# TensorE's turn in three blocks, and the expert bias moved from a matmul to VectorE

## The chip, the cores and the metric

One core of one Trainium2 chip runs the kernel as one program. The metric is the device time of one execution in microseconds, as the median of several runs: 759.63 us before the change (three runs, 759.25 to 761.01).

## What is computed

A graph-attention layer and a mixture-of-experts layer, each behind a layer norm and with a residual, on x of 128 x 128 x 128 float32 (128 graphs of 128 nodes with 128 features, 16384 tokens in all). Cut to the second layer, which the change is about:

```python
xf = layernorm(x).reshape(-1, 128)
H = gelu(xf @ W1 + b1)                       # 128 -> 512
probs = softmax(H @ Wg + bg)                 # 8 experts
assign = argmax(probs)
for e in range(8):
    y = H @ Wd[e] + bd[e]                    # 512 -> 128
    out += where(assign == e, probs[:, e] * y, 0)
x = x + out
```

Only the expert with the greatest probability is used for a token, times that probability.

## The kernel before, in words

The kernel has two parts. The first takes 32 groups of four graphs (512 tokens) through attention, the first layer of the experts and the gate. It gives each token an expert and writes its row to a scratch tensor in HBM, sorted by expert. A row has 132 numbers: 128 features, then the probability, the token's number, mean and reciprocal deviation for the norm. A table then says for every tile of 128 rows where it starts (`row_tab`) and which expert it has (`wd_tab`).

The second part takes those tiles in groups of four: 136 tiles, `NQ` = 34 groups. Each engine has its own stream of instructions, written out by hand in "slots": slot t of an engine works at group t - 1, t - 2 and so on, each step with its own lag. `slots` (L33) writes the first eight slots out, then a loop of four slots a round (24 in all), then the rest. Between engines there are only semaphores: `after` (L53) waits until another engine's count has reached a group. An instruction that waits holds what stands behind it on its engine.

The steps for a group, by engine, before the change:

- SyncE: `load_rows` (L335) reads a tile's row number into a register and starts a DMA of the four tiles into `crow`. It waits until the group four earlier has been combined (`c_out`), which frees the buffer.
- VectorE: `c_norm` (L1203) makes the normed rows `xn`; `c_lo` (L1217) makes the low part of the transposed rows, once ScalarE has made the high part; `c_out` (L1227) copies the tokens' numbers and combines `y * prob + row`, four SCALAR_TENSOR_TENSOR at L1236, into `cout`.
- TensorE: `c_xT` (L658) transposes the four tiles into PSUM bank 0; `c_hid` (L668) makes one of four chunks of 128 hidden features for all 512 tokens with three float32r matmuls (high x high, low weights x high, high x low; L573 to L575); `c_y` (L687) makes one tile's expert output: a bias matmul of three bfloat16 rows (L697), which starts the sum, and four float32 matmuls of 128 columns (L700). The expert of a tile is read into registers by `c_experts` (L679).
- ScalarE: `c_gelu` (L845) takes a chunk from PSUM to SBUF with its GELU (L852); `c_hi` (L836) makes the high part of the transposed rows (L843), between the second and the third chunk.
- GpSimd: `send_out` (L444) sends the four tiles to their tokens' places in the output by indirect DMAs (L455).

TensorE's slot alternates: a chunk of one group, a tile's experts of the group before it, and so on, with the transposes of a third group in the middle. Two PSUM banks take the chunks in turn, so a chunk waits for the GELU of the chunk two earlier. The bias is held as three bfloat16 parts in `bd3`, split by seven small VectorE steps in the last slots of the first part (L885 to L905).

Of the kernel before, what the change touches and what calls it, by code (L numbers as in the profile page):

```python
# [7 lines left out]
BF16 = mybir.dt.bfloat16  # L8
# [6 lines left out]
P = 128  # L15
TPG = 4
# [48 lines left out]
def build(nc, x, adj, g_w, g_a1, g_a2, g_a12, g_w1, g_w2, f_w1, f_b1, f_wg, f_bg, f_wd, f_bd, rows, out):  # L65
# [15 lines left out]
    with ctx:  # L81
        def sb(name, shape, dt=F32):
            return ctx.enter_context(nc.sbuf_tensor(name, shape, dt))

        def sem(name):
            return ctx.enter_context(nc.semaphore(name))
# [12 lines left out]
        wg = sb("wg", [P, NCH, QUAD])  # L99
        bg = sb("bg", [P, NE])  # L100
        wd = sb("wd", [P, NE * NCH * C])
        bd = sb("bd", [3, NE * C])
        bd_rest = sb("bd_rest", [3, NE * C])
        bd_hi, bd_mid = sb("bd_hi", [3, NE * C], BF16), sb("bd_mid", [3, NE * C], BF16)
        bd_low, bd_some = sb("bd_low", [3, NE * C], BF16), sb("bd_some", [3, NE * C], BF16)
        bd3 = sb("bd3", [3, NE * C], BF16)
        ident = sb("ident", [P, P])
        ones_row = sb("ones_row", [1, P])
        before = sb("before", [P, P], BF16)
# [89 lines left out]
        ps = ctx.enter_context(nc.psum_tensor("ps", [P, 8, 512], F32))  # L199
        B_TR, B_G, B_L, B_F2, B_SM, B_H, B_HID = 0, 1, 2, 3, 4, 5, 6  # L200
        B_Y = 2
        HID_BANK = (B_HID, B_HID + 1, B_F2, B_HID)

        F2_IN = 3
# [6 lines left out]
        def bank(b):  # L211
            return ps[:, b, :].rearrange("p (t c) -> p t c", t=TPG)

        gat_loaded, w_loaded, bd_loaded, wd_loaded = (sem(n) for n in ("gat_loaded", "w_loaded", "bd_loaded", "wd_loaded"))
        w1_parts, bd_parts = sem("w1_parts"), sem("bd_parts")
        ident_ok = sem("ident_ok")
        consts = sem("consts")
        setup_pe, setup_dve = sem("setup_pe"), sem("setup_dve")
# [14 lines left out]
        row_tab_ok, wd_tab_ok = sem("row_tab_ok"), sem("wd_tab_ok")  # L233
        rows_in = [sem(f"rows_in{i}") for i in range(RING)]
        out_sent = [sem(f"out_sent{i}") for i in range(2)]
        C_ = {n: sem("c_" + n) for n in ["xn", "xT_ps", "x_hi", "x_lo", "hid_ps", "hid", "y_ps", "out", "turn", "ids"]}

        def hold(eng, *waits):

# [51 lines left out]
        def _(sp):  # L291
            def load_weights(n):

                if n == 0:
                    for dst, src in ((w_sb[:], g_w), (a12_sb[:], g_a12), (a_sb[:, 0:1], g_a1), (a_sb[:, 1:2], g_a2),
                                     (w2v[:, 0:C], g_w2), (bg[0:1, :], f_bg.rearrange("(o e) -> o e", o=1))):
                        sp.dma_start(dst, src, allow_slow_non_contiguous=True).then_inc(gat_loaded, 16)
                if n == 1:
                    sp.wait_ge(consts, 23)
                    for dst, src in ((w1g[:], g_w1), (w1f[:], f_w1), (b1f[:], f_b1.rearrange("(h p) -> p h", p=P)),  # L300
                                     (wg[:, :, 0:NE], f_wg.rearrange("(h p) e -> p h e", p=P))):
                        sp.dma_start(dst, src, allow_slow_non_contiguous=True).then_inc(w_loaded, 16)
                if n == 3:
                    for k in range(3):
                        sp.dma_start(bd[k:k + 1, :], f_bd.rearrange("(o e) c -> o (e c)", o=1)).then_inc(bd_loaded, 16)
                    sp.dma_start(wd[:].rearrange("p (e h c) -> p e h c", e=NE, h=NCH),
                                 f_wd.rearrange("e (h p) c -> p e h c", p=P)).then_inc(wd_loaded, 16)

# [155 lines left out]
        def _(pe):  # L464
# [203 lines left out]
            def c_hid(t, h):  # L668
                q = back(t, 2, NQ)
                if q is None:  # L670
                    return
                after(pe, C_["x_hi"], q)
                after(pe, C_["x_lo"], q)
                n = q.n * NCH + h - 1
                if not (isinstance(n, int) and n <= 0):
                    pe.wait_ge(C_["hid"], n)
                hidden(h, ps[:, B_HID + h % 2, :], cx_hi[:, q.two], cx_lo[:, q.two]).then_inc(C_["hid_ps"], 1)

            def c_experts(t):  # L679

# [6 lines left out]
            def c_y(t, experts, b):  # L687

                q = back(t, 3, NQ)
                if q is None:  # L690
                    return
                w = experts[b]
                if isinstance(q.n, int) and q.n == 0:
                    pe.wait_ge(bd_parts, 7)
                after(pe, C_["hid"], q, 0, NCH)
                after(pe, C_["out"], q, 2)
                nc.tensor.matmul(bank(B_Y + q.two)[:, b, :], ones_bf[0:3, :], bd3[:, bass.ds(w * C, C)],  # L697
                                 start=True, stop=False)
                for h in range(NCH):
                    m = nc.tensor.matmul(bank(B_Y + q.two)[:, b, :], chT[:, q.two, h, b * P:(b + 1) * P],  # L700
                                         wd[:, bass.ds(w * (NCH * C) + h * C, C)], start=False,
                                         stop=(h == NCH - 1))
                m.then_inc(C_["y_ps"], 1)

            def slot_c(t):
                experts = c_experts(t)
                c_hid(t, 0)
                c_y(t, experts, 0)
                c_hid(t, 1)
                c_y(t, experts, 1)  # L710
                c_xT(t)
                c_hid(t, 2)
                c_y(t, experts, 2)
                c_hid(t, 3)
                c_y(t, experts, 3)

            slots(pe, slot_c, NQ, DEPTH2, PEEL2)

# [1 line left out]
        def _(act):  # L720
# [124 lines left out]
            def c_gelu(t, chunks):  # L845
                q = back(t, 2, NQ)
                if q is None:
                    return
                after(act, C_["y_ps"], q, 2, TPG)
                for h in chunks:  # L850
                    act.wait_ge(C_["hid_ps"], q.n * NCH + (h + 1))
                    nc.scalar.activation(chT[:, q.two, h, :], ps[:, B_HID + h % 2, :], ACT.Gelu,  # L852
                                         bias=b1f[:, h:h + 1]).then_inc(C_["hid"], 1)

            def slot_c(t):
# [7 lines left out]
        def _(dve):  # L863
# [14 lines left out]
            def split_w1():  # L878
# [2 lines left out]
                V.tensor_copy(w1_hi[:], w1f[:]).then_inc(w1_parts, 1)  # L881
                dve.wait_ge(w1_parts, 1)
                V.tensor_tensor(w1_lo[:], w1f[:], w1_hi[:].bitcast(F32), ALU.subtract).then_inc(w1_parts, 1)

            def split_bias_high():  # L885

                dve.wait_ge(ident_ok, 2)
                dve.wait_ge(bd_loaded, 16 * 3)
                V.tensor_copy(bd_hi[:], bd[:]).then_inc(bd_parts, 1)
                dve.wait_ge(bd_parts, 1)  # L890
                V.tensor_tensor(bd_rest[:], bd[:], bd_hi[:], ALU.subtract).then_inc(bd_parts, 1)
                V.tensor_scalar(bd_some[:], bd_hi[:], ident[0:3, 0:1], None, ALU.mult).then_inc(bd_parts, 1)
                dve.wait_ge(bd_parts, 2)
                V.tensor_copy(bd_mid[:], bd_rest[:]).then_inc(bd_parts, 1)

            def split_bias_low():
                dve.wait_ge(bd_parts, 4)
                V.tensor_tensor(bd_low[:], bd_rest[:], bd_mid[:], ALU.subtract).then_inc(bd_parts, 1)
                V.scalar_tensor_tensor(bd_some[:], bd_mid[:], ident[0:3, 1:2], bd_some[:], ALU.mult,
                                       ALU.add).then_inc(bd_parts, 1)  # L900

            def split_bias_last():
                dve.wait_ge(bd_parts, 6)
                V.scalar_tensor_tensor(bd3[:], bd_low[:], ident[0:3, 2:3], bd_some[:], ALU.mult,
                                       ALU.add).then_inc(bd_parts, 1)  # L905

            def x_ready(g):
                if isinstance(g.n, int):
# [216 lines left out]
            def slot(t):  # L1125
# [20 lines left out]
                d_probs_n(t)  # L1146
                d_xlo(t)

                draining = isinstance(t.n, int) and t.n >= NG + 4
                if draining:  # L1150
                    (split_bias_high, split_bias_last, lambda: None)[t.n - NG - 4]()
                d_f2(t)
                d_stats2(t)
                d_leaky(t)
# [11 lines left out]
                d_gate(t, 4)  # L1166
                d_gate(t, 5)
                d_gate(t, 6)
                if draining and t.n == NG + 4:
                    split_bias_low()  # L1170

            slots(dve, slot, NG, DEPTH1, PEEL1)

# [43 lines left out]
            def c_lo(t):  # L1217
                q = back(t, 1, NQ)
                if q is None:
# [4 lines left out]
                V.tensor_tensor(cx_lo[:, q.two], ps[:, B_TR, :], cx_hi[:, q.two].bitcast(F32),  # L1224
                                ALU.subtract).then_inc(C_["x_lo"], 1)

            def c_out(t):  # L1227
                q = back(t, 3, NQ)
                if q is None:
                    return  # L1230
                plain(dve, landed(out_sent[q.two], q, TPG, RING))
                plain(dve, of(C_["turn"], q, RING))
                V.tensor_copy(ctok[:, q.ring], crow[:, q.ring, :, TOKEN].bitcast(I32)).then_inc(C_["ids"], 1)
                after(dve, C_["y_ps"], q, 0, TPG)
                for b in range(TPG):
                    m = V.scalar_tensor_tensor(cout[:, q.ring, b, :], bank(B_Y + q.two)[:, b, :],  # L1236
                                               crow[:, q.ring, b, PROB:PROB + 1], crow[:, q.ring, b, 0:C],
                                               ALU.mult, ALU.add)
                m.then_inc(C_["out"], 1)

            def slot_c(t):
                c_norm(t)
                c_lo(t)
                c_out(t)

# [24 lines left out]
```

## Time and profile before

| what | us |
|---|---|
| median of three runs | 759.63 (759.25 to 761.01) |
| the profiled execution: span from first to last instruction | 760.99; of the three runs, 761.01 is the one it goes with |
| first part, about | 0 to 461 |
| second part, with its first transposes at 467 | 461 to 761 |
| TensorE busy | 666.4 (88%) |
| VectorE busy | 485.0 (64%) |
| ScalarE busy | 470.2 (62%) |
| GpSimd busy | 451.2 (59%) |

A timeline row gives start, duration, engine, line, operation, tiles and count; a float32 matmul shows as two passes, so the four of an expert tile are eight. The ends of matmuls are modelled and overlap, so what a matmul costs is read from one start to the next. The chain of waits follows the work that ended last back from its end; its pieces lie end to end, and its clock for TensorE runs some 0.25 us behind the rows' starts. PEq or PEldq marks what TensorE's instruction stream does itself (registers, branches, semaphores).

### The profile page before, as it was taken

What the parts mean: (1) busy time and instruction counts of PE and PEld (TensorE: products, weight loads), DVE (VectorE), ACT (ScalarE), POOL (GpSimd) and SP (SyncE); (2) the same over time, 40 slices, a digit from 0 to 9 for tenths busy, and PEclk for the clock granted to TensorE, in tenths of its full rate; (3) what the DMA queues carried; (4) which work ended last, traced back from release to release, by engine and by line L of the source; (5) the groups of instructions that cost most, each with busy time, mean ns of one, the idle gap of its engine ahead of it and who ended that gap; (6) DMA issues with size and microseconds to landing.
All of it is one profiled execution on the core that took longest, in us unless ns stands there. A gap on an engine that the chain in (4) does not pass through costs nothing.

```text
span 761.0 us, 18090 instructions
## 1 busy us (share of the span) xinstructions
PE 666.4 (88%) x4594; PEld 513.9 (68%) x4595; DVE 485.0 (64%) x2043; ACT 470.2 (62%) x972; POOL 451.2 (59%) x692
## 2 busy tenths in 40 slices
PE   3799899889888988988898643999999999999995
PEld 2577777667666766766676432777777777777774
DVE  4799999788988888897888583333433333333331
ACT  1589899789788887987888632444334434444340
POOL 4145677877777777877776561255455455455445
PEclk9999999999999999999999865999999999999998
DMA  4511212121211212121110013122222222222210
GB/s 129 153 57 44 75 54 79 50 71 57 63 62 45 77 45 76 49 73 52 60 39 23 22 51 75 33 70 69 58 64 72 60 61 69 60 60 69 64 46 28
DMA packets 66164, 46.82 MB, mean 62 GB/s; under 512 B 9131, under 2 KB 60843, under 8 KB 66121
## 3 DMA queue, kind: packets, MB, share of 16 engines
q1 hardware_dynamic: 56488, 28.64, 14.2%
q0 software_dynamic: 8480, 17.13, 7.0%
q10 hardware_dynamic: 1152, 0.54, 0.3%
q8 instruction: 20, 0.33, 0.2%
q14 instruction: 24, 0.19, 0.1%
HBM read 28.62 MB, written 18.17 MB: 61 GB/s over the span
## 4 chain that ended last, share of the span: by engine, by line
PE 40%; POOL 21%; issue 21%; DVE 9%; ACT 1%; POOLq 1%; DMA 1%; SPq 0%; DVEq 0%; ACTq 0%
PE ps L700 18%; POOL rows L428 12%; PE ps L573 5%; PE ps L574 5%; PE ps L575 5%; POOL rowb L395 3%; PE ps L697 3%; DVE fn L939 2%; PE ps L665 2%; DVE xn L1041 2%; POOL rstd L395 2%; POOL ve L393 2%; POOL spare L248 1%; DVE pr L1001 1%; POOL out L455 1%
## 5 line engine op out<-in xcount | busy, mean ns | idle before, releaser
L852 ACT ACTIVATE hT<-ps,b1f 128x512 f32<-128x512 f32 x136 | 93.4, 687 | 131.2 <-PE ps L575 128.3
L455 POOL DMA_INDIRECT out<-xb,desti x136 | 132.5, 974 | 50.4 <-issue 50.4
L428 POOL DMA_INDIRECT rows<-rowb,desti x128 | 133.7, 1044 | 43.4 <-issue 35.8
L700 PE MATMUL ps<-wd,hT 128*128 x1088 | 157.5, 288 | 0.0
L700 PEld LDWEIGHTS ps<-wd,hT 128*128 128x128 f32 x1088 | 131.6, 191 | 9.0
L573 PE MATMUL ps<-xT_hi,w_hi 128*128 128x512 f32 x264 | 124.5, 472 | 5.2 <-ACT xT_hi L792 2.9
L574 PE MATMUL ps<-xT_hi,w_lo 128*128 128x512 f32 x264 | 107.7, 408 | 0.0
L575 PE MATMUL ps<-xT_lo,w_hi 128*128 128x512 f32 x264 | 106.8, 405 | 0.0
L1236 DVE SCALAR_TENSOR_TENSOR xb<-ps,rowb 128x128 f32<-128x128 f32 x136 | 38.3, 345 | 86.2 <-PE ps L700 86.2
L1224 DVE TENSOR_TENSOR xT_lo<-ps,xT_hi 128x512 fp32r<-128x512 f32 x34 | 23.5, 692 | 100.6 <-PE ps L575 70.5
L405 POOL TENSOR_TENSOR rowb<-ex,rr 128x512 f32<-128x512 f32 x32 | 45.8, 1430 | 69.2 <-DVE ex L1014 40.6
L801 ACT ACTIVATE hT<-ps,b1f 128x512 f32<-128x512 f32 x128 | 82.5, 690 | 4.2 <-PE ps L575 3.7
L452 POOL TENSOR_TENSOR turn<-half 1x1 f32<-1x1 f32 x34 | 6.8, 200 | 108.4 <-DVE xb L1236 108.3
L573 PEld LDWEIGHTS ps<-xT_hi,w_hi 128*128 128x128 f32 x264 | 51.9, 197 | 16.5 <-issue 6.0
L575 PEld LDWEIGHTS ps<-xT_lo,w_hi 128*128 128x128 f32 x264 | 51.5, 195 | 12.5
L763 ACT ACTIVATE relu<-ps,vcol 128x128 f32<-128x128 f32 x128 | 36.5, 368 | 32.7 <-PE ps L526 32.1
L1041 DVE TENSOR_SCALAR xn<-rowb 128x128 f32<-128x128 f32 x128 | 35.7, 343 | 32.9 <-POOL rowb L395 32.9
L574 PEld LDWEIGHTS ps<-xT_hi,w_lo 128*128 128x128 f32 x264 | 52.2, 198 | 3.3 <-issue 0.2
L843 ACT CAST xT_hi<-ps 128x512 fp32r<-128x512 f32 x34 | 19.9, 585 | 50.9 <-PE ps L665 50.9
L552 PE MATMUL ps<-w1g,fT 128*128 128x128 f32 x256 | 50.1, 278 | 0.0
L553 PE MATMUL ps<-f,pT 128*128 128x128 f32 x256 | 50.0, 277 | 0.0
L775 ACT ACTIVATE pr<-lg,nmax 128x128 f32<-128x128 f32 x128 | 49.4, 389 | 0.0
(159 smaller groups left out, 1482.9 us busy)
## 6 DMA issues: line engine op xcount, KB each, us to landing
rowb<-rows SPq DMA_DIRECT2D x132, 66.0 KB
xb<-x SPq DMA_DIRECT2D x32, 256.0 KB, 2.9
adjb<-adj SPq DMA_DIRECT2D x32, 256.0 KB, 3.2
out<-xb,desti POOLq DMA_INDIRECT x136, 2.3
rows<-rowb,desti POOLq DMA_INDIRECT x128, 2.4
rows<-padrow ACTq DMA_DIRECT2D x4, 66.0 KB, 2.1
rows<-padrow SPq DMA_DIRECT2D x4, 66.0 KB, 2.0
rowb<-rows ACTq DMA_DIRECT2D x4, 66.0 KB
```

What stands on the lines that cost most here:

```text
L428: nc.gpsimd.indirect_dma_start(rows[:, :], bass.IndirectOffsetOnAxis(desti[:, g.ring, b:b + 1], 0), rowb[:, g.ring, b, :], None, bounds_ch ...
L455: nc.gpsimd.indirect_dma_start(out_rows[:, :], bass.IndirectOffsetOnAxis(ctok[:, q.ring, b:b + 1], 0), cout[:, q.ring, b, :], None, bounds ...
L552: nc.tensor.matmul(bank(B_H)[:, b, :], fT[:, g.ring, b * P:(b + 1) * P], w1g[:], start=True, stop=False)
L553: m = nc.tensor.matmul(bank(B_H)[:, b, :], pT[:, g.two, b * P:(b + 1) * P], f2[:, g.ring, b, :], start=False, stop=True)
L573: nc.tensor.matmul(acc, w_hi, hi, start=True, stop=False)
L574: nc.tensor.matmul(acc, w_lo, hi, start=False, stop=False)
L575: return nc.tensor.matmul(acc, w_hi, lo, start=False, stop=True)
L700: m = nc.tensor.matmul(bank(B_Y + q.two)[:, b, :], chT[:, q.two, h, b * P:(b + 1) * P], wd[:, bass.ds(w * (NCH * C) + h * C, C)], start=False,
L775: nc.scalar.activation(pr[:, g.two, b, :], lg[:, g.two, b, :], ACT.Exp, bias=nmax[:, g.two, b:b + 1], accum_out=psumr[:, g.two, b:b + 1]). ...
L801: nc.scalar.activation(hT[:, g.two, h, :], ps[:, HID_BANK[h], :], ACT.Gelu, bias=b1f[:, h:h + 1]).then_inc(S["hid_ok"], 1)
L852: nc.scalar.activation(chT[:, q.two, h, :], ps[:, B_HID + h % 2, :], ACT.Gelu, bias=b1f[:, h:h + 1]).then_inc(C_["hid"], 1)
L1041: m = V.tensor_scalar(xn2[:, g.two, b, :], rowb[:, g.ring, b, 0:C], rowb[:, g.ring, b, MEAN:MEAN + 1], rowb[:, g.ring, b, RSTD:RSTD + 1], ...
```

## The change

TensorE's slot is three blocks: all four chunks of one group, then the transposes, then the sixteen expert matmuls. The chunks have four PSUM banks (4 to 7), so a chunk waits for the GELU of the same chunk a group earlier. The bias matmul and the splitting of the bias go. The bias is loaded to all 128 partitions (`bd_all`), and a new VectorE step `c_base` writes `bias * prob + row` into `cout` before the experts' output is there; `c_out` then adds `y * prob` to that. VectorE so reads the experts' numbers into registers of its own, and the wait for the earlier sends of `cout` moves from `c_out` to `c_base`.

```diff
-        bd = sb("bd", [3, NE * C])
...
-        bd3 = sb("bd3", [3, NE * C], BF16)
+        bd_all = sb("bd_all", [P, NE * C])
...
-                    for k in range(3):
-                        sp.dma_start(bd[k:k + 1, :], f_bd.rearrange("(o e) c -> o (e c)", o=1)).then_inc(bd_loaded, 16)
+                    sp.dma_start(bd_all[:], f_bd.rearrange("(o e) c -> o (e c)", o=1).to_broadcast([P, NE * C])
+                                 ).then_inc(bd_loaded, 16)
...
-                n = q.n * NCH + h - 1
+                n = q.n * NCH + h - (NCH - 1)
...
-                hidden(h, ps[:, B_HID + h % 2, :], cx_hi[:, q.two], cx_lo[:, q.two]).then_inc(C_["hid_ps"], 1)
+                hidden(h, ps[:, C_HID + h, :], cx_hi[:, q.two], cx_lo[:, q.two]).then_inc(C_["hid_ps"], 1)
...
-                nc.tensor.matmul(bank(B_Y + q.two)[:, b, :], ones_bf[0:3, :], bd3[:, bass.ds(w * C, C)],
-                                 start=True, stop=False)
...
             def slot_c(t):
                 experts = c_experts(t)
-                c_hid(t, 0)
-                c_y(t, experts, 0)
-                c_hid(t, 1)
-                c_y(t, experts, 1)
+                for h in range(NCH):
+                    c_hid(t, h)
                 c_xT(t)
-                c_hid(t, 2)
-                c_y(t, experts, 2)
-                c_hid(t, 3)
-                c_y(t, experts, 3)
+                for b in range(TPG):
+                    c_y(t, experts, b)
...
+            def c_base(t):
+
+                q = back(t, 2, NQ)
...
+                plain(dve, landed(out_sent[q.two], q, TPG, RING))
+                experts = nc.values_load_multi_w_load_instructions(
+                    wd_tab[0:1, bass.ds(q.n * TPG, TPG)], [mybir.EngineType.DVE], min_val=0, max_val=NE - 1)[1]
+                for b in range(TPG):
+                    m = V.scalar_tensor_tensor(cout[:, q.ring, b, :], bd_all[:, bass.ds(experts[b] * C, C)],
+                                               crow[:, q.ring, b, PROB:PROB + 1], crow[:, q.ring, b, 0:C],
+                                               ALU.mult, ALU.add)
+                m.then_inc(C_["base"], 1)
...
             def slot_c(t):
                 c_norm(t)
+                c_base(t)
                 c_lo(t)
                 c_out(t)
```

On TensorE, in the loop of the second part, from the transposes to the first expert matmul. Before (`xn` is the normed rows, `xT_hi` and `xT_lo` their transposed parts, `w_hi` and `w_lo` the first layer's weights, `wd` the experts', `hT` the chunks; ISA is register work):

```order
L665 MATMUL ps<-ident,xn 128x128 [waits c_x_lo,c_xn]
L665 MATMUL ps<-ident,xn 128x128 x3
L676 REGISTER_ALU [waits c_x_lo,c_x_hi]
L573 MATMUL ps<-xT_hi,w_hi 128x512 [waits c_hid]
L574 MATMUL ps<-xT_hi,w_lo 128x512
L575 MATMUL ps<-xT_lo,w_hi 128x512
L697 ISA [waits c_out,c_hid]
L697 MATMUL ps<-bd,ones_bf 128x128
L700 ISA
L700 MATMUL ps<-wd,hT 128x128
```

The same place of the changed kernel (its own line numbers):

```order
L570 MATMUL ps<-xT_hi,w_hi 128x512 [waits c_hid,c_x_lo,c_x_hi]
L571 MATMUL ps<-xT_hi,w_lo 128x512
L572 MATMUL ps<-xT_lo,w_hi 128x512
L62 REGISTER_ALU
L662 MATMUL ps<-ident,xn 128x128 [waits c_x_lo,c_xn]
L662 MATMUL ps<-ident,xn 128x128 x3
L693 ISA [waits c_out,c_hid]
L693 MATMUL ps<-wd,hT 128x128
```

The wait for `xn` stands behind all twelve chunk matmuls now, and behind it come sixteen expert matmuls in a row, with no bias matmul ahead of each four.

On VectorE, one slot of the same loop before (`desti` is the tokens' numbers, `xb` is `cout`, `rowb` the loaded rows):

```order
L1213 TENSOR_SCALAR xn<-rowb 128x128 [waits c_xT_ps,rows_in2]
L1213 TENSOR_SCALAR xn<-rowb 128x128 x3
L62 REGISTER_ALU
L62 REGISTER_ALU [waits c_x_hi,c_xT_ps]
L1224 TENSOR_TENSOR xT_lo<-ps,xT_hi 128x512 [waits c_hid_ps]
```

And of the changed kernel:

```order
L1175 TENSOR_SCALAR xn<-rowb 128x128 [waits c_xT_ps,rows_in1]
L1175 TENSOR_SCALAR xn<-rowb 128x128 x3
L251 REGISTER_ALU
L1198 ISA [waits out_sent0]
L1198 TENSOR_LOAD wd_tab
L1198 ISA x8
L1201 ISA
L1201 SCALAR_TENSOR_TENSOR xb<-bd_all,rowb 128x128
```

Between `xn` and the low part stand a wait for the sends, a load of four registers and four SCALAR_TENSOR_TENSOR.

## Rows read from the trace of the kernel before

**Rows 1.** The page, busy us, share of the span and instructions of each engine:
```profile
PE 666.4 (88%) x4594; PEld 513.9 (68%) x4595; DVE 485.0 (64%) x2043; ACT 470.2 (62%) x972; POOL 451.2 (59%) x692
```
**Rows 2.** The chain of waits, 600 to 617 us: start us, us, what:
```profile
603.00 0.44 PE ps L665 x4
603.44 0.23 PE ps L573
603.67 0.24 PE ps L574
603.91 0.23 PE ps L575
604.14 0.16 PE ps L697
604.29 1.09 PE ps L700 x8
...
611.22 0.44 PE ps L665 x4
```
**Rows 3.** The timeline of TensorE in the first part: start, us, engine line op:
```profile
302.49 0.39 PE L573 MATMUL ps<-xT_hi,w_hi 128*128 128x512 f32 x1
...
303.18 1.02 PE L497 MATMUL ps<-fT,pair 128*128 128x512 f32 x2
...
305.88 0.38 PE L552 MATMUL ps<-w1g,fT 128*128 128x128 f32 x2
...
306.55 0.28 PE L553 MATMUL ps<-f,pT 128*128 128x128 f32 x1
```
**Rows 4.** TensorE's stream by lines: ns min/median/max, first and last start us, forms:
```profile
L684 PEldq FUSED_REGOPS  x5: 42/146/151, 604.6 to 605.9; - x5
...
L676 PEldq FUSED_REGOPS  x1: 47/47/47, 606.3 to 606.3; - x1
...
L700 PEldq FUSED_REGOPS  x4: 46/46/51, 607.0 to 607.4; - x4
...
L38 PEldq ALU_OP  x1: 32/32/32, 612.8 to 612.8; - x1
...
L38 PEldq FUSED_REGOPS  x1: 78/78/78, 613.2 to 613.2; - x1
```
**Rows 5.** The timeline of VectorE, 604 to 610 us:
```profile
604.26 0.69 DVE L1224 TENSOR_TENSOR xT_lo<-ps,xT_hi 128x512 fp32r<-128x512 f32 x1 [2.96 <-PE ps L575]
...
607.37 1.13 DVE L1236 SCALAR_TENSOR_TENSOR xb<-ps,rowb 128x128 f32<-128x128 f32 x4 [2.34 <-PE ps L700]
...
608.41 1.15 DVE L1213 TENSOR_SCALAR xn<-rowb 128x128 f32<-128x128 f32 x4
```
**Rows 6.** The timeline of GpSimd, one group's sends:
```profile
608.58 0.21 POOL L452 TENSOR_TENSOR turn<-half 1x1 f32<-1x1 f32 x1 [2.60 <-DVE xb L1236]
...
613.13 0.97 POOL L455 DMA_INDIRECT out<-xb,desti  x1 [0.30 <-issue]
```
**Rows 7.** VectorE beside GpSimd: line L1001 over the span, then timeline rows:
```profile
L1001 DVE TENSOR_TENSOR pr<-pr,rsum x32: 691/1705/1785, 26.8 to 413.4; 128x512 f32<-128x512 f32 x32
...
391.22 1.26 POOL L405 TENSOR_TENSOR rowb<-ex,rr 128x512 f32<-128x512 f32 x1 [1.63 <-DVE rr L1012]
391.27 1.76 DVE L1001 TENSOR_TENSOR pr<-pr,rsum 128x512 f32<-128x512 f32 x1
...
454.79 2.00 POOL L428 DMA_INDIRECT rows<-rowb,desti  x1 [0.17 <-issue]
```
**Rows 8.** The load of the experts' weights (L306), and the bias split's last step:
```profile
DMA to landing us min/median/max: 10.2/10.2/10.2
...
447.02 1.27 DVE L904 SCALAR_TENSOR_TENSOR bd<-bd_low,ident,bd_some 3x1024 bf16<-3x1024 bf16 x1
```
**Rows 9.** The timeline of TensorE, beginning and end of the steady turns:
```profile
483.78 0.48 PE L573 MATMUL ps<-xT_hi,w_hi 128*128 128x512 f32 x1
...
746.57 0.22 PE L697 MATMUL ps<-bd,ones_bf 3*128 x1
```

More of the change, by code:

```diff
@@ L101, in build @@
         wd = sb("wd", [P, NE * NCH * C])
-        bd = sb("bd", [3, NE * C])
-        bd_rest = sb("bd_rest", [3, NE * C])
-        bd_hi, bd_mid = sb("bd_hi", [3, NE * C], BF16), sb("bd_mid", [3, NE * C], BF16)
-        bd_low, bd_some = sb("bd_low", [3, NE * C], BF16), sb("bd_some", [3, NE * C], BF16)
-        bd3 = sb("bd3", [3, NE * C], BF16)
+        bd_all = sb("bd_all", [P, NE * C])
         ident = sb("ident", [P, P])
@@ L201, in build @@
         B_Y = 2
+        C_HID = 4
         HID_BANK = (B_HID, B_HID + 1, B_F2, B_HID)
@@ L214, in build @@
         gat_loaded, w_loaded, bd_loaded, wd_loaded = (sem(n) for n in ("gat_loaded", "w_loaded", "bd_loaded", "wd_loaded"))
-        w1_parts, bd_parts = sem("w1_parts"), sem("bd_parts")
+        w1_parts = sem("w1_parts")
         ident_ok = sem("ident_ok")
@@ L235, in build @@
         out_sent = [sem(f"out_sent{i}") for i in range(2)]
-        C_ = {n: sem("c_" + n) for n in ["xn", "xT_ps", "x_hi", "x_lo", "hid_ps", "hid", "y_ps", "out", "turn", "ids"]}
+        C_ = {n: sem("c_" + n) for n in ["xn", "xT_ps", "x_hi", "x_lo", "hid_ps", "hid", "y_ps", "base", "out", "turn", "ids"]}
         def hold(eng, *waits):
@@ L692, in c_y @@
                 w = experts[b]
-                if isinstance(q.n, int) and q.n == 0:
-                    pe.wait_ge(bd_parts, 7)
                 after(pe, C_["hid"], q, 0, NCH)
                 after(pe, C_["out"], q, 2)
-                nc.tensor.matmul(bank(B_Y + q.two)[:, b, :], ones_bf[0:3, :], bd3[:, bass.ds(w * C, C)],
-                                 start=True, stop=False)
                 for h in range(NCH):
                     m = nc.tensor.matmul(bank(B_Y + q.two)[:, b, :], chT[:, q.two, h, b * P:(b + 1) * P],
-                                         wd[:, bass.ds(w * (NCH * C) + h * C, C)], start=False,
+                                         wd[:, bass.ds(w * (NCH * C) + h * C, C)], start=(h == 0),
                                          stop=(h == NCH - 1))
@@ L851, in c_gelu @@
                     act.wait_ge(C_["hid_ps"], q.n * NCH + (h + 1))
-                    nc.scalar.activation(chT[:, q.two, h, :], ps[:, B_HID + h % 2, :], ACT.Gelu,
+                    nc.scalar.activation(chT[:, q.two, h, :], ps[:, C_HID + h, :], ACT.Gelu,
                                          bias=b1f[:, h:h + 1]).then_inc(C_["hid"], 1)
@@ L883, in split_w1 @@
                 V.tensor_tensor(w1_lo[:], w1f[:], w1_hi[:].bitcast(F32), ALU.subtract).then_inc(w1_parts, 1)
[L885 to L905, printed above, removed]
             def x_ready(g):
@@ L1147, in slot @@
                 d_xlo(t)
-                draining = isinstance(t.n, int) and t.n >= NG + 4
-                if draining:
-                    (split_bias_high, split_bias_last, lambda: None)[t.n - NG - 4]()
                 d_f2(t)
@@ L1168, in slot @@
                 d_gate(t, 6)
-                if draining and t.n == NG + 4:
-                    split_bias_low()
             slots(dve, slot, NG, DEPTH1, PEEL1)
@@ L1225, in c_lo @@
                                 ALU.subtract).then_inc(C_["x_lo"], 1)
+            def c_base(t):
+                q = back(t, 2, NQ)
+                if q is None:
+                    return
+                if isinstance(q.n, int) and q.n == 0:
+                    dve.wait_ge(bd_loaded, 16)
+                    dve.wait_ge(wd_tab_ok, 1)
+                plain(dve, landed(out_sent[q.two], q, TPG, RING))
[6 more added lines that the diff above has]
+                m.then_inc(C_["base"], 1)
             def c_out(t):
@@ L1230, in c_out @@
                     return
-                plain(dve, landed(out_sent[q.two], q, TPG, RING))
                 plain(dve, of(C_["turn"], q, RING))
@@ L1234, in c_out @@
                 after(dve, C_["y_ps"], q, 0, TPG)
+                after(dve, C_["base"], q)
                 for b in range(TPG):
                     m = V.scalar_tensor_tensor(cout[:, q.ring, b, :], bank(B_Y + q.two)[:, b, :],
-                                               crow[:, q.ring, b, PROB:PROB + 1], crow[:, q.ring, b, 0:C],
+                                               crow[:, q.ring, b, PROB:PROB + 1], cout[:, q.ring, b, :],
                                                ALU.mult, ALU.add)
```

## The prediction

> **What bounds the kernel now.** I read the page's busy times first: TensorE 88%, every other engine under 65% [rows 1]. Busy matmul time alone doesn't prove a bound, since matmuls overlap, so next comes the chain of waits in a steady stretch of the second part. There every piece is TensorE's, each beginning where the one before ends [rows 2]: four transposes 0.44 us, then per tile of 128 tokens three chunk matmuls 0.23 + 0.24 + 0.23, the bias matmul 0.16 and the eight passes of four expert matmuls 1.09. Such a tile takes 1.95 us, and from one set of transposes to the next (603.00 to 611.22) a turn takes 8.22 us = 4 x 1.95 + 0.44. So the second part is TensorE's order, back to back, and a change of that order is worth what it takes from the 8.22 us.
>
> **What the new order costs on TensorE.** How fast the same work goes in blocks is seen in the first part, where two chunks stand behind each other and sixteen full float32 passes too [rows 3]. Two L573 to L575 runs: the second goes from 302.49 to 303.18, 0.69 us; I use 0.70, the sum in [rows 2]. Float32 matmuls of 128 columns: from 305.88 to 306.55 three of them, 0.223 each. Four would be 0.89; behind a bias matmul four take 1.09. So the bias matmul costs its own 0.16 and 0.20 more in the run behind it: 0.36 a tile, 1.43 a turn. The new turn is 4 x 0.70 + 0.44 + 16 x 0.223 = 6.81 us. The first part shows no gap from chunks to a float32 matmul (305.88 follows three float32r matmuls), so I price the two block borders at nothing; the bound above is the price of one border of today, 0.36.
>
> **The register loads.** Each turn TensorE's instruction stream loads four expert numbers. It goes from the load's first row at 604.6 to the next chunk's at 606.3, 1.7 us, then sends expert matmuls at 0.13 apart (607.0 to 607.4) [rows 4]. Today that is hidden, since the stream is ahead of the array. In the new order it stands at the transposes until `xn` is there. `xn` is written at 608.41 + 1.15 = 609.56 [rows 5]; the turn before ended on the chain at 604.29 + 1.09 + 1.95 = 607.33, so it comes 2.23 us into the turn. Four chunks cover 2.80, so the transposes themselves don't wait. But behind them the stream still has sixteen matmuls (2.1), about 0.1 of waits a tile (0.4), the load (1.7) and the next chunk's waits (0.2): 2.23 + 4.4 = 6.6 us, and 0.1 to 0.2 until the array has it, against 6.81. That leaves nothing to spare, and at each fourth turn a branch of 0.4 (612.8 to 613.2) comes on top [rows 4]. Bounds: 0 (all hidden, as today) and 1.7 (nothing hidden). I take 0.25 a turn, nearest to the row that shows it hidden, for one branch in four and a little each time: 7.06 us.
>
> **The other engines.** VectorE runs today 1.13 (`c_out`), 1.15 (`xn`) and 0.69 (the low part) a turn [rows 5], and the ids' small copy. `c_base` adds four SCALAR_TENSOR_TENSOR, at `c_out`'s 1.13 for four, and four register loads on its own stream, priced as TensorE's 1.7 if nothing runs beside them: 4.2 us of work, at most 5.9, under 7.06. It stands behind `xn`, so TensorE's transposes don't wait for it; the low part comes behind it at about 4.9 us into the turn (at most 6.6), still before the next chunks. The new wait for `out_sent` in `c_base` is for a group sent about a turn and a half earlier. ScalarE, busy 62% of the span [rows 1], keeps its five operations a turn; its high-part copy now waits for later transposes with two GELUs queued behind it, and the four banks let the chunks go on meanwhile. GpSimd's sends go from 608.58 to 613.13 + 0.97, 5.5 us [rows 6]. The four row loads have, as today, a turn between the `out` that releases them and their `xn`, now 1.2 us less; today `xn` begins right behind `c_out` and waits for none [rows 5].
>
> **VectorE against GpSimd.** `c_base` reads two tensors of SBUF, unlike `c_out`, whose first is in PSUM. In this trace a TENSOR_TENSOR of that kind took 1.76 us beside a GpSimd TENSOR_TENSOR and 0.69 at its fastest, and a send took 2.00 instead of 0.97 while VectorE had the TENSOR_TENSOR of its tables [rows 7]. So I let `c_base` push GpSimd's sends back by its whole 1.1: 6.6, just under the turn. The lower price is 0, the higher is a rival below. The Trainium skill ("SBUF — State Buffer", "SBUF: two separate sides") speaks against this part: a VectorE operation with two SBUF inputs and a GpSimd operation that reads SBUF take a shared pair of ports in turn, "the other fully blocks". The two slowed rows agree with that; by it GpSimd would stay within the turn, or, if sends also hold up `c_base`, the time is that of rival 3.
>
> **Ends.** Loading the bias to 128 partitions is 0.5 MB ahead of the experts' 2.1 MB, which took 10.2 us to land [rows 8]: up to 2.5 us for the x tile queued behind them, 0 if that has slack; I take 1.5. The bias split goes from VectorE's drain; of its last step, 1.27 us right before the routing of the last group [rows 8], I count 0.6, the rest waits for TensorE anyway. Net +0.9. In the fill the second transposes come behind four chunks instead of two, 1.4 us later, and the turn behind it, the first with expert tiles, is 1.4 us shorter as the others are: together nothing.
>
> **The sum.** From 483.78 to 746.57 [rows 9] there are 32 turns, 262.8 us. New: 31 x 7.06 + one without transposes 6.4 = 225.3. The tail behind 746.57 is GpSimd's two last groups of sends, unchanged. So -37.5 + 0.9 = -36.6. The profiled execution's span is 761.0, and it is the slowest of the three runs (761.01, 1.4 above the median 759.63). From its span the sum gives 724.4, as a median **723.0 us**. Limits of this case: 0 to 0.5 us a turn for the loads, 715 to 731.
>
> **Rivals.**
> 1. No gap at all: the stream stays ahead as today, a turn is 6.81, 7.8 us less than my sum: 715. For it: no row today shows a stall at the load. Against: the new wait for `xn` is later in the turn. With no start delay, 713.
> 2. Only the bias matmul's own time goes: the 0.20 in the run behind it isn't its doing but that of leaving the chunks. A turn is 8.22 - 4 x 0.16 = 7.58 and 32 turns give 20.5: 740. For it: the 0.20 is seen only at that place. Against: [rows 3], the passes behind chunks.
> 3. VectorE becomes the bound: every one of the four `c_base` operations waits for a send in progress, 0.97 each. VectorE's turn is 1.13 + 1.15 + 4 x (0.28 + 0.97) + 0.69 = 8.0 us and 0.1 for the ids; 31 turns save 0.1 each, 1.5 in the last: about 756. From more than 0.97 per operation it turns slower. For it: the 1.76. Against: a send is not the TENSOR_TENSOR that did that.
> 4. Slower: the register load is not hidden. If the stream can be only a few matmuls ahead, it ends the sixteen expert matmuls at the array's own pace and only then loads: 6.81 + 1.7 = 8.51, 0.29 more a turn, 769 us with the start. It decides from 1.41 us unhidden a turn. For it: sixteen matmuls now stand in one run before the load. Against: today the load begins at 604.6, when a whole run and a chunk are still to be worked.
> That the change doesn't do what it says is not a case: the order of instructions shows the blocks and no bias matmul.
>
> **Chances.** Forecast (715 to 731) 0.56, rival 1 0.20, rival 2 0.10, rival 3 0.08, rival 4 0.06. The range takes in the forecast and rivals 1 and 2, 713 to 741, and leaves 0.14 out. About 0.2% (1.5 us) is what a measurement of this kernel can tell from no change. Faster: the first four less a little of rival 3, 0.93; within it: 0.02, from rivals 3 and 4; slower: 0.05.
>
> **What would show it.** Right: the chain of waits in the second part still all TensorE's, a turn of 6.8 to 7.3 us from transposes to transposes, expert passes of 0.223 a matmul across tile borders, no idle between chunks and transposes, and small gaps before the first chunk of a turn, most at each fourth. Wrong: pieces of VectorE or GpSimd on that chain, `c_base` rows well over 0.35 us, transposes that wait for `xn`, sends over 1.0 us so that GpSimd never idles, or a turn over 7.6 us.

## The result, and the profile after

The changed kernel takes 720.34 us (median of four runs, 719.4 to 722.0) against 759.92 of the kernel before beside it: a ratio of 0.948, 95% interval 0.946 to 0.950. Forecast were 723.0, from 713 to 741. The profiled execution of it has a span of 720.2 and a time of 722.0.

The page, busy us by engine; it answers to [rows 1]:

```profile
PE 620.5 (86%) x4458; PEld 510.0 (71%) x4459; DVE 516.1 (72%) x2173; ACT 462.9 (64%) x972; POOL 451.1 (63%) x692
```

TensorE has 136 instructions less (the bias matmuls) and is busy 45.9 us less; VectorE has 31.1 us more. The chain of waits in the second part, which answers to [rows 2] (start us, us, what):

```profile
577.40 0.44 PE ps L662 x4
577.83 3.57 PE ps L693 x32
581.41 0.31 PE ps L570
...
584.30 0.44 PE ps L662 x4
...
591.12 0.44 PE ps L662 x4
...
595.13 0.34 issue
```

Every piece is still TensorE's, except the last (`issue`: the profile shows nothing that the array waits for). The sixteen expert matmuls (32 passes) take 3.57 us, 0.223 each, across the tiles' borders. Turns, from transposes to transposes, are 6.90 (577.40 to 584.30) and 6.82 (584.30 to 591.12); at 595.13 the array waits for its own instruction stream, as the experiment on the register loads shows. The timeline of TensorE gives the limits of the stretches, which answers to [rows 9] (start, us, engine line op, idle before and releaser):

```profile
466.73 1.08 PE L662 MATMUL ps<-ident,xn 128*128 128x128 f32 x4 [17.11 <-DVE xn L1175]
...
476.59 0.48 PE L570 MATMUL ps<-xT_hi,w_hi 128*128 128x512 f32 x1 [1.52 <-ACT xT_hi L832]
...
479.48 0.60 PE L662 MATMUL ps<-ident,xn 128*128 128x128 f32 x4
...
483.40 0.48 PE L570 MATMUL ps<-xT_hi,w_hi 128*128 128x512 f32 x1
...
695.38 0.60 PE L662 MATMUL ps<-ident,xn 128*128 128x128 f32 x4
...
702.18 7.31 PE L693 MATMUL ps<-wd,hT 128*128 x64
```

The last row holds two groups' experts, so the last group's begin at 702.18 + 3.57 = 705.75, as before's did at 746.57. In the table the fill is the stretch in which the first groups come in, until every turn has all its work, and the tail is what follows the start of the last group's experts.

| stretch | before | after | difference | forecast |
|---|---|---|---|---|
| to the second part's first transposes | 467.17 | 466.73 | -0.4 | +0.9 |
| fill, to the first full turn | 16.61 | 16.67 | +0.1 | 0 |
| 32 turns | 262.79 | 222.35 | -40.4 | -37.5 |
| tail | 14.4 | 14.4 | 0 | 0 |
| span | 761.0 | 720.2 | -40.8 | -36.6 |

VectorE and GpSimd in such a turn (timeline), then all sends of the second part, before and after (one line's instructions: ns min/median/max, first and last start):

```profile
576.75 1.13 DVE L1201 SCALAR_TENSOR_TENSOR xb<-bd_all,rowb 128x128 f32<-128x128 f32 x4
...
576.57 0.99 POOL L452 DMA_INDIRECT out<-xb,desti  x1 [0.50 <-issue]
```
```profile
L455 POOL DMA_INDIRECT out<-xb,desti x136: 966/972/991, 486.0 to 757.6; - x136
```
```profile
L452 POOL DMA_INDIRECT out<-xb,desti x136: 966/972/1122, 485.6 to 716.9; - x136
```

`c_base` takes 1.13 us, as `c_out` does, and runs from 576.75 to 577.88 beside a send that takes 0.99. A send takes 972 ns at the median, before and after; the longest 1122 instead of 991.

### The profile page after: what moved, and what is told of

The parts are those of the page before. It is cut to its first block, busy times and chain, and to the rows that moved or that the text cites. A ratio compares the mean times of both kernels' runs of the same rounds, so it can differ in the third digit from the quotient of the medians.

```text
span 720.2 us, 18264 instructions
## 1 busy us (share of the span) xinstructions
PE 620.5 (86%) x4458; PEld 510.0 (71%) x4459; DVE 516.1 (72%) x2173; ACT 462.9 (64%) x972; POOL 451.1 (63%) x692
## 4 chain that ended last, share of the span: by engine, by line
PE 35%; POOL 23%; issue 22%; DVE 9%; ACT 1%; POOLq 1%; DMA 1%; SPq 0%; DVEq 0%; ACTq 0%
PE ps L693 15%; POOL rows L425 12%; PE ps L570 6%; PE ps L572 5%; PE ps L571 5%; POOL rowb L392 3%; DVE fn L906 2%; PE ps L662 2%; POOL rstd L392 2%; DVE xn L1008 2%; POOL ve L390 2%; POOL spare L245 2%; POOL out L452 1%; DVE pr L968 1%; DVE ex L981 1%
## 5 line engine op out<-in xcount | busy, mean ns | idle before, releaser
L425 POOL DMA_INDIRECT rows<-rowb,desti x128 | 132.1, 1032 | 43.8 <-issue 35.9
L841 ACT ACTIVATE hT<-ps,b1f 128x512 f32<-128x512 f32 x136 | 89.9, 691 | 88.6 <-PE ps L572 88.2
L693 PE MATMUL ps<-wd,hT 128*128 x1088 | 126.9, 275 | 0.0
L693 PEld LDWEIGHTS ps<-wd,hT 128*128 128x128 f32 x1088 | 124.2, 192 | 0.1
L570 PE MATMUL ps<-xT_hi,w_hi 128*128 128x512 f32 x264 | 116.2, 440 | 8.4 <-ACT xT_hi L781 2.9
L1215 DVE SCALAR_TENSOR_TENSOR xb<-ps,rowb,xb 128x128 f32<-128x128 f32 x136 | 38.3, 344 | 73.5 <-PE ps L693 73.5
L790 ACT ACTIVATE hT<-ps,b1f 128x512 f32<-128x512 f32 x128 | 82.4, 690 | 3.8 <-PE ps L572 3.3
L752 ACT ACTIVATE relu<-ps,vcol 128x128 f32<-128x128 f32 x128 | 36.6, 368 | 33.9 <-PE ps L523 33.5
L523 PE MATMUL ps<-fT,gT 128*128 128x128 f32 x256 | 46.5, 303 | 0.0
```

The costliest lines, as they stand in the source:

```text
L425: nc.gpsimd.indirect_dma_start(rows[:, :], bass.IndirectOffsetOnAxis(desti[:, g.ring, b:b + 1], 0), rowb[:, g.ring, b, :], None, bounds_ch ...
L570: nc.tensor.matmul(acc, w_hi, hi, start=True, stop=False)
L790: nc.scalar.activation(hT[:, g.two, h, :], ps[:, HID_BANK[h], :], ACT.Gelu, bias=b1f[:, h:h + 1]).then_inc(S["hid_ok"], 1)
L841: nc.scalar.activation(chT[:, q.two, h, :], ps[:, C_HID + h, :], ACT.Gelu, bias=b1f[:, h:h + 1]).then_inc(C_["hid"], 1)
```

## The experiments

My theory after the result: all of the gain is the bias matmul's, and the blocks bring nothing of their own; what the forecast missed is the size of the stall at the register loads. The rivals were those of the forecast, that the blocks give back the 0.20 behind a bias matmul (its second), that VectorE and GpSimd hold each other up (its third). All ten runs, with the kernel before beside each at 759.9 to 760.6. "Turn" is the mean of 31 turns in the profiled execution, from the third transposes of the second part to the last (479.48 to 695.38 above); "first" is the start of the first transposes.

| kernel | median us | ratio to before, 95% | turn | first |
|---|---|---|---|---|
| before | 759.92 | | 8.22 | 467.2 |
| after | 720.34 | 0.948 (0.946 to 0.950) | 6.96 | 466.7 |
| bias_only | 712.94 | 0.937 (0.935 to 0.939) | 6.81 | 465.9 |
| bias_only_2, the same again | 714.49 | 0.940 (0.938 to 0.942) | 6.82 | 465.2 |
| blocks_only | 763.62 | 1.004 (1.003 to 1.005) | 8.29 | 465.5 |
| full_rows | 731.65 | 0.962 (0.960 to 0.964) | 7.33 | 463.6 |
| bias_f32 | 797.65 | 1.049 (1.046 to 1.051) | 9.28 | 465.0 |
| early_load | 715.60 | 0.941 (0.940 to 0.943) | 6.81 | 464.3 |
| inter_unrolled | 713.75 | 0.938 (0.937 to 0.940) | 6.79 | 465.5 |
| two_banks | 729.53 | 0.959 (0.957 to 0.961) | 7.27 | 464.2 |
| double_base | 718.36 | 0.945 (0.943 to 0.948) | 6.96 | 463.9 |
| inter_late | 713.26 | 0.938 (0.937 to 0.940) | 6.81 | 465.8 |

**The bias alone** (bias_only: the changed kernel with before's order and two banks).

```diff
-                for h in range(NCH):
-                    c_hid(t, h)
+                c_hid(t, 0)
+                c_y(t, experts, 0)
+                c_hid(t, 1)
+                c_y(t, experts, 1)
                 c_xT(t)
-                for b in range(TPG):
-                    c_y(t, experts, b)
+                c_hid(t, 2)
+                c_y(t, experts, 2)
+                c_hid(t, 3)
+                c_y(t, experts, 3)
```

> The order of before (a chunk, a tile's experts, in turn; two banks), but the bias on VectorE and no bias matmul. Theory (all of the gain is the bias matmul's, 0.36 a tile, its own 0.16 and 0.20 around it; a change from chunks to float32 matmuls is free, one back costs at most 0.09): a turn is 2.80 + 0.44 + 3.49 + 4 x 0.09 = 7.1 us at most, 6.8 at least, no stall for the register loads: 716 to 725 us, the same as the whole change within 0.7%. Rival (the blocks give the 0.20 back, the bias matmul costs only its own 0.16): 7.58 a turn, about 740.

It takes 712.94 us, less than the bottom of what I expected. It is 7 us (1.0%) less than the whole change, where I expected the same within 0.7%. Its chain of waits:

```profile
579.98 0.44 PE ps L662 x4
581.11 0.89 PE ps L693 x8
...
586.77 0.44 PE ps L662 x4
...
590.38 0.46 PE ps L570
```

Eight passes between chunks take 0.89 (1.09 behind a bias matmul), and a turn is 6.79: borders between chunks and expert matmuls cost nothing either way. At the loop's branch (590.38) one chunk matmul appears 0.23 longer. So the rival falls: the 0.20 goes with the bias matmul, without blocks.

**The blocks alone** (blocks_only: before with the blocks and four banks, bias matmul and split kept).

```diff
-                c_hid(t, 0)
-                c_y(t, experts, 0)
...
+                for h in range(NCH):
+                    c_hid(t, h)
                 c_xT(t)
...
+                for b in range(TPG):
+                    c_y(t, experts, b)
```

> Three blocks and four banks, but the bias matmul and its split kept as before. Theory: the bias matmul costs 0.36 wherever it stands among float32 matmuls, so a turn is 6.82 + 4 x 0.36 = 8.24, with the small stall of the whole change at most 8.4: 759 to 766 us, no gain. Rival (the blocks take the 0.20 away): 7.46 to 7.6 a turn, 736 to 745.

763.62, inside the theory's range, and 3.6 us slower than before. Its chain:

```profile
586.47 0.16 PE ps L698
586.62 1.09 PE ps L701 x8
587.71 0.16 PE ps L698
```

In a block too a tile takes 0.16 + 1.09. Both parts of the 1.43 us a turn are the bias matmul's, wherever it stands.

**What of the bias matmul costs it.** Two kernels. In full_rows, before's bias matmul reads 128 rows (125 of them zeros, which GpSimd writes once at the start) instead of three:

```diff
-        bd3 = sb("bd3", [3, NE * C], BF16)
+        bd3 = sb("bd3", [P, NE * C], BF16)
...
-                nc.tensor.matmul(bank(B_Y + q.two)[:, b, :], ones_bf[0:3, :], bd3[:, bass.ds(w * C, C)],
+                nc.tensor.matmul(bank(B_Y + q.two)[:, b, :], ones_bf[:], bd3[:, bass.ds(w * C, C)],
```

> The kernel before with one thing changed: the bias matmul reads all 128 partitions (the three bias rows and 125 rows of zeros, 128 rows of ones) instead of three. Theory (the 0.36 is the price of few rows: the weights of a matmul with another number of rows are not loaded while the matmul before it runs, neither on the way in nor on the way back): the bias matmul costs what a bfloat16 matmul of 128 rows and columns costs in the first part, 0.06, and at most 0.06 in the float32 matmul behind it: a turn of 6.85 + 4 x (0.06 to 0.12) = 7.1 to 7.3, 719 to 729 us. Rival (it is the change of type, or the start of a sum, whatever the rows): still 0.36 a tile, 758 to 762.

In bias_f32, the whole change with the bias back in a matmul, float32 and of one row:

```diff
+                nc.tensor.matmul(bank(B_Y + q.two)[:, b, :], ones_row[0:1, :], bd_all[0:1, bass.ds(w * C, C)],
+                                 start=True, stop=False)
...
-                c_base(t)
```

> The whole change, but the bias back on TensorE, as one float32 matmul of one row of ones instead of three bfloat16 rows, and no c_base. Theory (of the 0.36 only a part is a fifth matmul; the rest is the change to bfloat16 and back): a fifth float32 matmul costs what the other four do, 0.22, a turn is 6.82 + 4 x 0.22 = 7.7, 743 to 748 us. Rival (any fifth matmul that begins a tile costs 0.36, whatever its type): 8.24, 759 to 766.

full_rows takes 731.65: 28.9 us won from before by zeros, though 2.7 above my range; bias_f32 takes 797.65, which neither side of its expectation has. Their chains, full_rows first:

```profile
573.75 0.07 PE ps L698
573.82 0.95 PE ps L701 x8
```
```profile
579.87 0.41 PE ps L694 x2
580.28 1.09 PE ps L697 x8
```

With 128 rows the bias costs 0.07 and 0.06 in the run behind (0.95 against 0.89), 0.13 in place of 0.36. One float32 row costs 0.41 for its two passes and again 0.20 behind: 0.61. So the rows are most of the price, and the type isn't what makes it dear. The rows of weight loads (PEld) and matmuls (PE) agree. Before, then full_rows, then bias_only, at the border from a chunk to the next matmul:

```profile
603.75 0.39 PE L575 MATMUL ps<-xT_lo,w_hi 128*128 128x512 f32 x1
604.06 0.09 PEld L697 LDWEIGHTS ps<-bd,ones_bf 3*128 3x128 bf16 x1 [0.36 <-issue]
604.07 0.23 PE L697 MATMUL ps<-bd,ones_bf 3*128 x1
604.22 0.30 PEld L700 LDWEIGHTS ps<-wd,hT 128*128 128x128 f32 x2
604.22 0.49 PE L700 MATMUL ps<-wd,hT 128*128 x2
```
```profile
584.11 0.39 PE L576 MATMUL ps<-xT_lo,w_hi 128*128 128x512 f32 x1
584.34 0.10 PEld L698 LDWEIGHTS ps<-bd,ones_bf 128*128 128x128 bf16 x1 [0.27 <-issue]
584.34 0.20 PEld L701 LDWEIGHTS ps<-wd,hT 128*128 128x128 f32 x1
584.41 0.33 PE L701 MATMUL ps<-wd,hT 128*128 x1
```
```profile
582.31 0.39 PE L572 MATMUL ps<-xT_lo,w_hi 128*128 128x512 f32 x1
582.31 0.42 PEld L693 LDWEIGHTS ps<-wd,hT 128*128 128x128 f32 x2
582.54 0.27 PE L693 MATMUL ps<-wd,hT 128*128 x1
```

In bias_only the experts' weights begin to load with the chunk matmul ahead of them (582.31), 0.23 before their own matmul. With three rows the bias's weights load only 0.31 after that chunk matmul began, and the experts' weights (604.22) 0.16 later, with no lead on their matmul. With 128 rows they load beside the bias matmul, 0.07 ahead. That loads go ahead only between matmuls of as many rows is my reading of these rows, and not all of them bear it out: with 128 rows the bias's own weights (584.34) have no lead on their matmul either. The prices are shown; why the rows matter is not. The Trainium skill ("TensorE: Matmul & The Clock Gate", "Why this matters for your kernels") says of few rows that a single matmul of 32 takes the "same time as K=128". The two bias matmuls' own records agree, 0.23 us for three rows and for 128 (their ends are modelled). But by the starts, the one of three rows costs 0.36 us with what it does to the run behind it and the one of 128 costs 0.13; a matmul of 32 rows stands in no run here.

**The register loads** (early_load: the changed kernel, one line moved).

```diff
-                experts = c_experts(t)
                 for h in range(NCH):
                     c_hid(t, h)
+                experts = c_experts(t)
                 c_xT(t)
```

> The whole change with TensorE's load of the four expert numbers moved from the head of the turn to behind the chunks, ahead of the wait for xn. Theory (the 0.45 to 0.62 that each fourth turn is longer is the load, pushed out by the sixteen expert matmuls ahead of it and the loop's branch): every turn 6.82, 31 x 0.145 less, 715 to 717 us. Rival (the branch alone, by its jump): each fourth turn stays 7.3 to 7.4, 719 to 721.

715.60, as the theory has it. TensorE's stream by line (ns min/median/max, first and last start), first in the changed kernel, in a turn that ends with the branch, then here, in a turn that begins behind one:

```profile
L693 PEldq FUSED_REGOPS  x16: 46/46/56, 590.7 to 593.0; - x16
...
L38 PEldq COMPARE_BRANCH  x1: 215/215/215, 593.2 to 593.2; - x1
...
L681 PEldq TENSOR_LOAD <-wd_tab x1: 338/338/338, 593.6 to 593.6; - x1
...
L673 PEldq FUSED_REGOPS  x1: 51/51/51, 595.4 to 595.4; - x1
```
```profile
L681 PEldq TENSOR_LOAD <-wd_tab x1: 329/329/329, 589.2 to 589.2; - x1
...
L693 PEldq FUSED_REGOPS  x16: 46/46/51, 592.1 to 594.4; - x16
...
L673 PEldq FUSED_REGOPS  x1: 42/42/42, 594.6 to 594.6; - x1
```

In the changed kernel the stream sends sixteen matmuls, takes the branch, loads and reaches the next chunk at 595.4; the array was done at 595.13 by the chain above. In early_load the load stands in the time in which the stream waits for `xn` anyway, and the next chunk comes at 594.6, 1.9 us before the array is free (593.00 + 3.57 on its chain). Behind the branch itself the first chunk stands in the stream at 588.3, and the array is free at 589.76. Its turns are 6.80 to 6.82, the branch's too. So with the load out of the way the branch does not stall. Load and branch together cost 0.45 to 0.62 in each fourth turn of the changed kernel. The load alone costs 0 to 0.13 in the others, but 0.25 and 0.44 in two turns of the loop's first round; why more there wasn't tried.

**The branch in before's order** (inter_unrolled: bias_only, TensorE's slots written out).

```diff
-            slots(pe, slot_c, NQ, DEPTH2, PEEL2)
+            slots(pe, slot_c, NQ, DEPTH2, PEEL2 + 5 * RING)
```

> The order of before with the bias on VectorE, as in the first experiment, and TensorE's second part written out but for one round of its loop (28 slots instead of 8). Theory (the 0.23 by which each fourth turn is still longer there is the loop's branch, behind which the stream has to catch up): the turns of 7.02 become 6.79, 5 x 0.23 less, about 711 to 712 us. Rival (what is late there is not the branch's): no change, 713; or straight code is fetched more slowly: over 714.

Its turns are all 6.78 or 6.79, so the longer ones do go; over 31 turns that is 0.8 us in place of my 1.2. In the time, 713.75 against 712.94 and 714.49, it can't be seen. In the size of the effect the expectation missed.

**The banks** (two_banks: the changed kernel with the two chunk banks of before, in `c_hid` and in the GELU).

```diff
-                n = q.n * NCH + h - (NCH - 1)
+                n = q.n * NCH + h - 1
...
-                hidden(h, ps[:, C_HID + h, :], cx_hi[:, q.two], cx_lo[:, q.two]).then_inc(C_["hid_ps"], 1)
+                hidden(h, ps[:, B_HID + h % 2, :], cx_hi[:, q.two], cx_lo[:, q.two]).then_inc(C_["hid_ps"], 1)
```

> The whole change but with the two chunk banks of before. Theory (with the chunks in a row a GELU of 0.69 is longer than the chunk it stands beside, so the third chunk waits for the first GELU): 0.3 us a turn at the third chunk, perhaps 0.6 with what then comes late in the stream: 728 to 740 us. Rival (ScalarE keeps up): 720 to 722.

729.53. Its chain goes through ScalarE:

```profile
576.32 0.24 PE ps L572
...
576.58 0.70 ACT hT L841
...
577.32 0.50 PE ps L570
```

The third chunk waits for the first GELU, 0.3 us a turn. In before's order two banks cost nothing. So the four banks are needed by the blocks, and pay only for them.

**VectorE's room** (double_base: `c_base`'s four operations done first into `lg`, a buffer of the first part, then as they are).

```diff
                 for b in range(TPG):
+                    V.scalar_tensor_tensor(lg[:, q.two, b, :], bd_all[:, bass.ds(experts[b] * C, C)],
+                                           crow[:, q.ring, b, PROB:PROB + 1], crow[:, q.ring, b, 0:C],
+                                           ALU.mult, ALU.add)
+                for b in range(TPG):
                     m = V.scalar_tensor_tensor(cout[:, q.ring, b, :], bd_all[:, bass.ds(experts[b] * C, C)],
```

> The whole change with c_base's four operations done twice, the first time into a buffer that nobody reads. Theory (c_base and GpSimd's sends do not hold each other up here, and VectorE has 1.1 us a turn to spare): sends stay at 0.98, c_base at 0.28 an operation, 719 to 723 us. Rival (the port pair is shared: each such operation keeps a send waiting or waits for one): sends over 1.1, turns 0.3 to 1.1 longer, 730 to 755.

718.36, with the same turn as the changed kernel, 6.96, to 0.01. Its span is 3.4 us shorter (716.8 against 720.2): 2.9 of that stand ahead of the first transposes and 0.5 in the fill. So 1.1 us more a turn on VectorE costs nothing. The sends are not at 0.98, though: of 136, eight took 1.90 to 1.92 us (all sends, and one of the eight in GpSimd's timeline; then VectorE's timeline beside it):

```profile
L452 POOL DMA_INDIRECT out<-xb,desti x136: 966/978/1921, 482.3 to 713.5; - x136
...
546.37 1.92 POOL L452 DMA_INDIRECT out<-xb,desti  x1 [0.30 <-issue]
```
```profile
546.31 1.12 DVE L1205 SCALAR_TENSOR_TENSOR xb<-bd_all,rowb 128x128 f32<-128x128 f32 x4
547.37 0.67 DVE L1186 TENSOR_TENSOR xT_lo<-ps,xT_hi 128x512 fp32r<-128x512 f32 x1
547.97 0.32 DVE L1215 COPY desti<-rowb 128x4 int32<-128x4 int32 x1
```

It ends with the copy, at 548.29. So do the other seven, each to 0.01 us. That doesn't make the copy the cause: beside ten sends of the usual 0.97 to 1.02 the copy also ends with the send and takes 0.27 to 0.43 instead of 0.15 or 0.16, so there it may be the copy that is held. GpSimd has the room for the long sends too.

**The start** (inter_late: bias_only with the bias loaded at `n == 8` instead of 3; bias_only_2 is its neighbour).

```diff
-                if n == 3:
+                if n == 8:
                     sp.dma_start(bd_all[:], f_bd.rearrange("(o e) c -> o (e c)", o=1).to_broadcast([P, NE * C])
                                  ).then_inc(bd_loaded, 16)
+                if n == 3:
```

> The first experiment's kernel (order of before, bias on VectorE) with the 0.5 MB load of the bias moved from group 3 to group 8 of the first part, behind the experts' weights. Theory (the 1.4 us for which VectorE waits for the x tile at 38 us are made up again a few us later, and the first part's end is set by other things): the wait is gone in the trace, the time within 0.2% of its neighbour here without the move. Rival (the start's delay lasts to the end): 1.0 to 1.5 us less.

> The first experiment's kernel again, as the neighbour of the one with the late load: 711 to 715 us, as there. If the late load is worth anything, this one is 1.0 to 1.5 us longer than its neighbour.

713.26 against 714.49, and the intervals of the two overlap. The first statistics of the fifth x tile on VectorE's timeline, in before, the changed kernel, bias_only_2 and inter_late:

```profile
38.27 0.88 DVE L920 BATCH_NORM_STATS2 bn<-xb 128x6 f32<-128x128 f32 x4 [0.16 <-DMA xb<-x]
```
```profile
39.31 0.87 DVE L887 BATCH_NORM_STATS2 bn<-xb 128x6 f32<-128x128 f32 x4 [1.39 <-DMA xb<-x]
```
```profile
37.84 0.87 DVE L891 BATCH_NORM_STATS2 bn<-xb 128x6 f32<-128x128 f32 x4 [0.88 <-DMA xb<-x]
```
```profile
37.35 0.83 DVE L892 BATCH_NORM_STATS2 bn<-xb 128x6 f32<-128x128 f32 x4
```

The wait of 0.88 is there in bias_only_2, and it goes with the late load. But it doesn't last. In bias_only_2 VectorE's multiplication of the probabilities (the line of [rows 7]) began at 43.13 us and took 0.69; in inter_late it began at 43.49 and took 1.30, so the delay is made up there already. In the changed kernel it took 0.69 at 44.6 where before it took 1.30 at 44.2, and by 424.9 us its chain stood 0.2 us ahead of before's. Over all twelve kernels the first transposes lie between 463.6 and 467.2, whatever the start does: differences of this size in the first part can't be told from chance here. A gain of 1 us is not excluded.

## Why the prediction was right

By its steps:

- **The bound**, TensorE's order back to back: right. The gain is 32 turns of it.
- **0.36 a tile for the bias matmul**, 0.16 of its own and 0.20 in the run behind: right, to 0.01 us of the turn (6.82 where nothing stalls, against 6.81). The trace of before had it in its last group already, whose four tiles follow each other without chunks, 1.24 us apart; I had used the first part's rows instead.
- **The register loads, 0.25 a turn**: the mechanism right, the size too large. The stream reaches the next chunk 7.1 us into a turn with a branch (588.31 to 595.4), where I had counted 6.6 and 0.4 for the branch; but only those turns stall much (0.45 to 0.62), and the mean turn is 6.96, a stall of 0.15. 31 x 0.1 = 3.0 us is most of what the sum missed in its span (724.4 against 720.2). Rival 1 (no stall, 715) is what early_load does, at 715.6; rival 4 is this stall again, far from the 1.41 from which it would have decided.
- **The start, +0.9**: -0.4. The delay of 1.5 at the load appeared (VectorE's operation 1.04 us later), but I let it last to the end; the first part made it up. Of the 0.6 for the absent split the runs show at most 0.2: the changed kernel is 0.2 ahead at 424.9 and 0.4 at the first transposes.
- **The fill, 0, and the tail, 0**: right, but in the fill by luck. I had the second transposes 1.4 later and the next turn 1.4 shorter. They came 2.4 later (7.74 behind the first ones instead of 5.34), the third ones then 2.0 sooner (5.01 instead of 7.03), and the stretch from there to the first full turn is 0.3 shorter (3.92 instead of 4.24). A chunk of the fill took 1.28 us instead of 0.70, since TensorE began it, after 17.1 us without work, at a granted clock of 0.50, its lower level of 1.2 GHz, and stayed there to about 474; I had priced it at the clock of the full turns. And the chunks waited 1.52 us for the late transposes (476.59).
- **`c_base` hidden on VectorE**: right, with 1.1 us to spare. **Sends pushed back by up to 1.1**: too high; they took 972 ns at the median, as before. Rival 3 falls, and rival 2 with blocks_only and bias_only. The Trainium skill ("SBUF — State Buffer", "SBUF: two separate sides") has the block for a VectorE operation with two SBUF inputs "only against a GpSimd op that reads SBUF"; I took a send for such an operation. `c_base` and these sends run beside each other at their usual length, so either a send isn't one, or the rule doesn't hold for this pair. The send of 2.00 in [rows 7] speaks for a block, these 136 against it; no run here settles it. The eight long sends of double_base look like a block, and what sets it off stays open.
- **From span to median, -1.4**: I took the profiled execution of before for the run of 761.01. Each run that lists both has a time about 1.8 us over its span, so with a span of 761.0 it can't be that run. This offset was a guess; after the change the median (720.34) lies 0.1 above the profiled span. That it brought the forecast nearer to the result, from 724.4 to 723.0, is luck.
- **The range, 713 to 741**: it took in rival 2 (740), whose mechanism the runs refute. So that the time fell inside it shows little; what shows the mechanism are the turn and the two experiments that take the edits apart.

What the prediction did not see: it priced the sum of two edits and never asked what the bias alone would do. Its own rows had the answer (the load hidden in before's order, borders that cost nothing): a turn of about 6.8 without blocks. The blocks cost 6.9 us of span, 720.2 against bias_only's 713.3: 4.7 in the 31 turns (215.9 against 211.2, the stall), 0.9 in the fill between the first and the third transposes (12.75 against 11.81), 0.4 behind the last, and 0.8 ahead of the first, which is within the scatter.

## To carry to other kernels

Price each edit of a change also by itself: here one edit gains about 46 us, and the other gives 6 to 7 back. Here a small matmul with few rows between full ones cost more than its row says: look at the starts of the matmuls behind it, and if it must stay, try filling its rows up with zeros. Here the register loads cost nothing where the stream had to wait anyway.

## What was not expected of the hardware

A bias matmul of one float32 row among float32 matmuls of 128 rows costs 0.61 us, nearly three times such a full one (0.22). Zeros in 125 rows made a kernel 28.9 us faster. Sends of 0.97 us ran beside `c_base` nearly unchanged in the changed kernel (136 sends, none over 1.13); with `c_base` doubled eight took twice as long, and all eight ended with a copy on VectorE; what they waited for wasn't tried. The fastest versions are those with before's order and the bias on VectorE, 713 to 714 us. Writing out the loop on top of it takes 0.8 us from the turns and nothing that the time shows. Putting the loads early wasn't tried in that order, where all that the turns still lose to load and branch is those 0.8 us.
